# Cross-attention scores from stacked high and low halves of q, turned by DMA, with the output product two tiles behind

## The diff under test

- The q product gives q by rows (12 matmuls of 512 columns, x as the stationary operand). ScalarE writes its high half twice and VectorE its low half once per head, beside 32 columns of zeros, into q_row; two transposing DMAs of 128x1024 turn that into queries (per head 128 rows: high, high, low, zeros).
- The keys are stored per head as 96 rows (high, low, high), brought there by 12 DMAs before the tiles. The score of a head is one matmul with 96 contraction rows and 77 columns: 16 per tile in place of 12 of 308 columns.
- The high and low halves of x are transposed by one DMA of 128x1024 instead of two of 128x512. The normalised x carries its scale already, so its low half is a plain subtraction.
- The output product and what follows it (o_high, o_low, gate, residual) run two tiles behind the scores (the residual three); orders on all engines change accordingly, and w_out moves from VectorE to GpSimd.

The diff, cut to its core (the first tile's and the last tile's own orders are mostly left out):

```diff
-Q_JOB, OT_JOB, WO_JOB = range(3)
+Q_JOB, WO_JOB, OT_JOB = range(3)
 TURNED = 2 * 16
+
+PLACES = ("h", "h", "l")
+STACK = len(PLACES) * DH
+KEYS_STACKED = 4 * len(PLACES) * 16
...
-        Kh, Kl = (sb(n, [P, BATCH, GROUPS, GK], F16) for n in ("Kh", "Kl"))
+        keys = sb("keys", [STACK, 4, GROUPS * BATCH * KEYS], F16)
+        q_row = sb("q_row", [P, HEADS * P], F16)
+        q_parts = q_row[:].rearrange("p (h s d) -> p h s d", s=P // DH, d=DH)
+        queries = sb("queries", [P, HEADS, P], F16)
...
-            def turn_weight(u):
+            def turn_weight_high(u):
                 sp.wait_ge(wT_hi, u + 1)
                 sp.dma_start_transpose(by_chunk(Fh[:, u * D:(u + 1) * D]), w_h).then_inc(w_turned, 16)
+
+            def turn_weight_low(u):
                 sp.wait_ge(wT_lo, u + 1)
                 sp.dma_start_transpose(by_chunk(Fl[:, u * D:(u + 1) * D]), w_l).then_inc(w_turned, 16)
 
             def turn_x(t):
                 sp.wait_ge(q_ps, t)
-                sp.wait_ge(xT_hi, t + 1)
-                sp.dma_start_transpose(by_chunk(xTh[:]), x_h).then_inc(x_turned, 16)
                 sp.wait_ge(xT_lo, t + 1)
-                sp.dma_start_transpose(by_chunk(xTl[:]), x_l).then_inc(x_turned, 16)
-
+                sp.dma_start_transpose(by_chunk(xT[:].rearrange("p s n -> p (s n)")), K["zTh"][:].rearrange("p s n -> p (s n)")).then_inc(x_turned, 16)
+
+            def turn_q(t):
+                sp.wait_ge(q_lo, t + 1)
+                for h in range(2):
+                    wait_past(sp, scores, 2 * t - 1 + h)
+                    heads = slice(h * HEADS // 2, (h + 1) * HEADS // 2)
+                    sp.dma_start_transpose(queries[:, heads, :], q_row[:, heads.start * P:heads.stop * P]).then_inc(q_turned[h], 16)
+
+            def stack_keys(place):
+                half = {"h": kTh, "l": kTl}["hlh"[place]]
+                for i in range(4):
+                    sp.dma_start(keys[place * DH:(place + 1) * DH, i, :], half[i * DH:(i + 1) * DH, :]).then_inc(keys_stacked, 16)
+
+            sp.wait_ge(keys_hi, 2)
+            stack_keys(0)
+            stack_keys(2)
+            sp.wait_ge(keys_lo, 2)
+            stack_keys(1)
+            turn_q(0)
             load(2)
-            for t in range(TILES):
+            load(3)
+            turn_q(1)
+            turn_x(2)
+            turn_weight_high(0)
+            turn_weight_low(0)
+            for t in range(1, TILES):
+                turn_weight_high(t)
+                if t + 2 < TILES:
+                    turn_x(t + 2)
+                if t + 1 < TILES:
+                    turn_q(t + 1)
+                if t == TILES - 2:
+                    sp.wait_ge(w_x_done, TILES)
+                    load_unit(LAST_UNIT, 1)
+                turn_weight_low(t)
                 if t + 3 < TILES:
                     load(t + 3)
-                if t == 0:
-                    turn_x(2)
-                turn_weight(t)
-                if 0 < t < TILES - 2:
-                    turn_x(t + 2)
-                if t == TILES - 3:
-                    sp.wait_ge(w_x_done, TILES)
-                    load_unit(LAST_UNIT, 1)
             sp.wait_ge(w_turned, TURNED * TILES)
...
             def row_rstd(t, a):
+
+                share, eps = (K["share"], K["eps"]) if is_tile(t, TILES) else (x_share, x_eps)
                 pool.wait_ge(squares_summed, t - 1)
-                nc.gpsimd.tensor_tensor(var[:, a, :], square_sum[:, a, :], K["share"][:], ALU.mult).then_inc(var_done, 1)
+                nc.gpsimd.tensor_tensor(var[:, a, :], square_sum[:, a, :], share[:], ALU.mult).then_inc(var_done, 1)
...
+                nc.gpsimd.tensor_scalar(w_out[:, a, :], w_scale[:], X_SCALE if is_tile(u, Z_JOB) else W_SCALE, None,
+                                        ALU.mult).then_inc(w_out_done, 1)
...
             def step(t, a, j):
                 norm = not isinstance(t, int) or t + 3 <= TILES
                 weight_divide(t + 1, 1 - a)
+                if past(t, 3):
+                    residual(t - 3)
                 pool.wait_ge(w_abs_done, t + 2)
-                if past(t, 2):
-                    residual(t - 2)
+                if norm:
+                    row_mean(t + 3, 1 - a)
                 weight_round(t + 1, 1 - a, t + 3 if norm else None)
-                if norm:
-                    row_rstd(t + 3, 1 - a)
-
-            over_tiles(pool, step, tail=2)
+
+            over_tiles(pool, step, head=2, tail=2)
...
             def keys_high(bank):
-                act.wait_ge(zeroed, 2)
                 act.wait_ge(keys_ps, bank + 1)
-                for g in (2 * bank, 2 * bank + 1):
-                    for i in range(4):
-                        rows = slice(DH * i, DH * i + DH)
-                        ps = key_block(key_banks[bank][rows], g).rearrange("p (b k) -> p b k", k=KEYS)
-                        nc.scalar.activation(Kh[rows, :, g, i * KEYS:(i + 1) * KEYS], ps, ACT.Copy,
-                                             scale=K_SCALE / (C_SCALE * W_SCALE)).then_inc(keys_hi, 1)
+                nc.scalar.activation(kTh[:, bank_keys(bank)], key_banks[bank][:, 0:2 * BATCH * KEYS], ACT.Copy,
+                                     scale=K_SCALE / (C_SCALE * W_SCALE)).then_inc(keys_hi, 1)
...
-                nc.scalar.activation(x_h, xn[:, a, :], ACT.Copy, scale=X_SCALE).then_inc(xT_hi, 1)
+                    act.wait_ge(x_turned, 16 * (t - 2))
+                nc.scalar.activation(x_h, xn[:, a, :], ACT.Copy).then_inc(xT_hi, 1)
 
             def q_high(t, a, r):
                 act.wait_ge(q_ps, t + 1)
-                nc.scalar.activation(qTh[:, a, :], ring[r][:], ACT.Copy, scale=Q_FACTOR).then_inc(q_hi, 1)
+                if is_tile(t, 0):
+                    act.wait_ge(zeroed, 1)
+                else:
+                    act.wait_ge(q_turned[1], 16 * t)
+                if is_tile(t, 1):
+                    act.wait_ge(q_turned[0], 16)
+                nc.scalar.activation(q_parts[:, :, 0:2, :], by_head(ring[r]).unsqueeze(2).broadcast_to([P, HEADS, 2, DH]),
+                                     ACT.Copy, scale=Q_FACTOR).then_inc(q_hi, 1)
...
             def step(t, a, j):
...
                     norm = not isinstance(t, int) or t + 3 <= TILES
-                    weight_high(t)
                     if not isinstance(t, int) or t + 2 <= TILES:
                         row_apply(t + 2, a)
                     if ahead(t, 2):
                         x_row_high(t + 2, a)
-                    weight_abs(t + 1)
-                    exp(t, 0)
                     if norm:
                         row_sum(t + 3, 1 - a, j + 1 + a)
+                    weight_high(t)
+                    exp(t, 0)
+                    if past(t, 2):
+                        o_high(t - 2, slot(1 - a, OT_JOB))
+                    weight_abs(t + 1)
                     q_high(t + 1, 1 - a, slot(a, Q_JOB))
-                    o_high(t - 1, slot(a, OT_JOB))
                     p_high(t, 0)
                     if norm:
                         row_square(t + 3, 1 - a)
                     exp(t, 1)
-                    gate(t - 1, slot(a, WO_JOB))
                     p_high(t, 1)
+                    if past(t, 2):
+                        gate(t - 2, slot(a, WO_JOB))
...
             def x_row_low(t, a):
                 dve.wait_ge(xT_hi, t + 1)
-                if not is_tile(t, 2):
-                    dve.wait_ge(x_turned, TURNED * (t - 2))
-                nc.vector.scalar_tensor_tensor(out=x_l, in0=xn[:, a, :], scalar=X_SCALE, in1=x_h,
-                                               op0=ALU.mult, op1=ALU.subtract).then_inc(xT_lo, 1)
+                nc.vector.tensor_tensor(x_l, xn[:, a, :], x_h, ALU.subtract).then_inc(xT_lo, 1)
...
             def q_low(t, a, r):
                 dve.wait_ge(q_hi, t + 1)
-                nc.vector.scalar_tensor_tensor(out=qTl[:, a, :], in0=ring[r][:], scalar=Q_FACTOR, in1=qTh[:, a, :],
+                nc.vector.scalar_tensor_tensor(out=q_parts[:, :, 2, :], in0=by_head(ring[r]), scalar=Q_FACTOR, in1=q_parts[:, :, 0, :],
                                                op0=ALU.mult, op1=ALU.subtract).then_inc(q_lo, 1)
...
+                wait_past(dve, w_out_done, u)
...
-                wait_past(dve, w_q_done, u - 1)
-                nc.vector.tensor_scalar(w_out[:, a, :], w_scale[:], X_SCALE if is_tile(u, Z_JOB) else W_SCALE, None,
-                                        ALU.mult).then_inc(w_out_done, 1)
...
             def step(t, a, j):
-                first = is_tile(t, 0)
-                weight_amax(t + 1, 1 - a, j + a)
-                weight_scale(t + 1)
-                weight_inverse(t + 1, 1 - a)
-                if not first:
-                    p_low(t - 1, 1)
+                if is_tile(t, 0):
+                    first_step(t, a, j)
+                    return
+                p_low(t - 1, 1)
                 softmax_max(t, 0)
                 softmax_shift(t, 0)
-                if not first:
```

(270 more changed lines are left out.)

74 lines of the change are left out of this document (40 added, 34 removed).

## The program it belongs to

```python
# x [2, 2048, 512], ctx [2, 77, 512], 16 heads of 32
q = heads(layernorm(x) @ Wq) * 32 ** -0.5
k, v = heads(ctx @ Wk), heads(ctx @ Wv)
scores = einsum('bhqd,bhkd->bhqk', q, k) + (1 - mask) * finfo.min
out = einsum('bhqk,bhkd->bhqd', softmax(scores), v)
x = x + tanh(g_xattn) * (merge_heads(out) @ Wo)
h = silu(fp4_linear(layernorm(x), w_gate)) * fp4_linear(layernorm(x), w_up)
x = x + tanh(g_ffn) * fp4_linear(h, w_down)
# fp4_linear quantises both operands to FP4 in blocks of 16, then multiplies
```

## Baseline

| | |
|---|---|
| time, median of 3 runs | 1091.13 us (1089.55 to 1092.09) |
| the profiled execution's own time | 1091.52 us |
| its span | 1089.7 us |
| PE, PEld busy | 1034.8 us (95%), 603.3 us (55%) |
| DVE, ACT, POOL busy | 905.2 us (83%), 531.0 us (49%), 470.8 us (43%) |
| from 200 to 300 us (attention): PE, PEld, DVE, ACT, POOL busy | 97.10, 77.04, 90.19, 80.11, 81.13 us |
| the same stretch: granted clock, DMA share, GB/s | 1.00, 0.48, 104 |
| from 500 to 600 us (feed-forward): PE, PEld, DVE, ACT, POOL busy | 100.00, 48.01, 84.14, 36.95, 29.76 us |

### One profiled run, no edit

The page is one execution under the profiler, slowest core; times in us unless marked ns, Lnnn a source line. Parts: engine busy times, 40 slices in busy tenths (PEclk is TensorE's granted clock), DMA queues, the critical chain, the costliest instruction groups (busy, mean ns, idle before and its releaser), DMA issues.

```text
span 1089.7 us, 21399 instructions
## 1 busy us (share of the span) xinstructions
PE 1034.8 (95%) x7384; PEld 603.3 (55%) x7384; DVE 905.2 (83%) x1591; ACT 531.0 (49%) x961; POOL 470.8 (43%) x625
## 2 busy tenths in 40 slices
PE   3789999999999787999999999999999999999998
PEld 3677777777777543444444444444444444444444
DVE  6888988988989758787888788788878887887867
ACT  5678787787787443343333334333433333343221
POOL 4478878878778522222233233223222232332120
PEclk9999999999999998999999999999999999999999
DMA  6263443553433102223223222322232232223214
GB/s 220 58 108 88 116 105 88 111 104 96 109 88 82 30 10 46 47 55 66 63 46 70 57 56 46 72 65 46 57 66 60 46 72 58 52 46 72 65 37 83
DMA packets 211667, 77.97 MB, mean 72 GB/s; under 512 B 195739, under 2 KB 198043, under 8 KB 211637
## 3 DMA queue, kind: packets, MB, share of 16 engines
q1 hardware_dynamic: 210917, 77.49, 32.1%
q10 hardware_dynamic: 720, 0.09, 0.1%
HBM read 21.71 MB, written 8.39 MB: 28 GB/s over the span
## 4 chain that ended last, share of the span: by engine, by line
PE 60%; DVE 1%; ACT 1%; POOL 1%; issue 0%; DMA 0%; SPq 0%; ACTq 0%; DVEq 0%; POOLq 0%
PE down_ps L1611 20%; PE gate_ps L1588 20%; PE up_ps L1588 20%; PE late_ps L1628 1%; DMA hTl<-h_l 0%; DVE h_neg L1427 0%; ACT squares L1273 0%; ACT z L1279 0%; DVE z_x L1383 0%; DVE h_x L1421 0%; POOL f_rstd L1220 0%; ACT h_h L1308 0%; ACT row L1269 0%; DVE z_amax L1369 0%; SPq L1174 0%
## 5 line engine op out<-in xcount | busy, mean ns | idle before, releaser
L1233 POOL TENSOR_TENSOR h_q<-h_neg,h_nscale 128x768 f32<-128x768 f32 (+1 forms) x62 | 99.8, 1609 | 323.3 <-DVE h_neg L1427 323.3
L1588 PE MATMUL gate_ps<-Fh,zTh 128*128 128x512 f16 (+1 forms) x384 | 139.3, 363 | 3.4 <-ACT silu L1296 2.3
L1588 PE MATMUL up_ps<-Fh,zTh 128*128 128x512 f16 (+1 forms) x384 | 139.4, 363 | 2.1 <-DVE h L1404 2.1
L1296 ACT ACTIVATE silu<-gate_ps 128x512 f32<-128x512 f32 (+1 forms) x96 | 53.5, 557 | 178.4 <-PE gate_ps L1588 178.2
L1588 PE MATMUL gate_ps<-Fh,zTl 128*128 128x512 f16 (+1 forms) x384 | 139.4, 363 | 0.0
L1588 PE MATMUL gate_ps<-Fl,zTh 128*128 128x512 f16 (+1 forms) x384 | 139.4, 363 | 0.0
L1588 PE MATMUL up_ps<-Fl,zTh 128*128 128x512 f16 (+1 forms) x384 | 139.4, 363 | 0.0
L1588 PE MATMUL up_ps<-Fh,zTl 128*128 128x512 f16 (+1 forms) x384 | 139.3, 363 | 0.0
L1404 DVE SCALAR_TENSOR_TENSOR h<-up_ps,silu 128x512 f32<-128x512 f32 (+1 forms) x96 | 62.1, 646 | 87.3 <-PE up_ps L1588 86.4
L1611 PE MATMUL down_ps<-Fh,hTh 128*128 128x512 f16 x341 | 130.0, 381 | 4.1 <-DMA hTl<-h_l 4.1
L1611 PE MATMUL down_ps<-Fl,hTh 128*128 128x512 f16 x341 | 130.0, 381 | 0.0
(11 more groups left out here) (223 smaller groups left out, 2702.1 us busy)
## 6 DMA issues: line engine op xcount, KB each, us to landing
w_raw<-in_units SPq DMA_DIRECT2D x33, 256.0 KB, 2.6
X<-in_x SPq DMA_DIRECT2D x32, 256.0 KB, 3.1
out_x<-X SPq DMA_DIRECT2D x32, 256.0 KB, 2.3
X<-in_Wk SPq DMA_DIRECT2D x2, 512.0 KB, 8.0
X<-in_Wq SPq DMA_DIRECT2D x2, 512.0 KB, 9.5
X<-in_Wv SPq DMA_DIRECT2D x1, 1024.0 KB, 10.5
X<-in_Wo SPq DMA_DIRECT2D x1, 1024.0 KB, 11.1
hTh<-h_h SPq DMA_TRANSPOSE x34, 3.7
```

The source lines that it names most:

```text
L1233: nc.gpsimd.tensor_tensor(blocks(h_q[:, halves[i]]), blocks(h_neg[:, halves[i]]), block_scalars(h_nscale[:, half_blocks[i]], half_blocks[i ...
L1296: nc.scalar.activation(silu[:, i, 0:width(c)], gate_ps[i][:, 0:width(c)], ACT.Silu, scale=1 / (X_SCALE * W_SCALE)).then_inc(S["silu"], 1)
L1588: last = nc.tensor.matmul(dst[:, 0:width(c)].rearrange("p (u n) -> p u n", n=P), x[:, a, at], w[:, units + first:units + first + count, k, :],
```

## Forecast, written ahead of the run

A loop through q's transposing DMAs was to bound the tile at 9.6 us: 0.7 us less on 30 tiles, 22 us, against about 5 at the start and 2 at the end; 15 us less, 1075 us, range 1060 to 1094.

## On the chip

Slower: a run takes 5.0% more time than it did.

The change makes the kernel slower: 1146.24 us (median, 1145.84 to 1147.14) against 1091.61 us, ratio 1.0501 (95% interval 1.0488 to 1.0514). The forecast was 1075 us and faster.

The account below looks back on a forecast made before the run.

Parts of the forecast that it names:

- TensorE's saving: Attention, TensorE: sixteen 77-column score matmuls take 0.5 to 0.9 us against 1.57, saving 0.7 to 1.0 us a tile, to about 9.4.
- ScalarE's extra for q's doubled high half: Attention, ScalarE: writing twice the elements in q's high half costs about 0.4 us more, still under 9.2 us a tile.
- The loop from q to the next score: Attention: q_low ends 5.8 us in, transposes land in about 3.1, score takes 0.5; closes at 9.4 to 9.7 us, setting the tile.
- The feared way to a slower kernel: Attention DMA engines: doubled transposed blocks land q 1.5 us later, loop 10.6 us, kernel about 1105 us; slower overall given 0.14.
- VectorE's floor: Attention, VectorE: losing w_out and part of x's scaled subtraction saves 0.3 to 0.4 us, leaving about 9.2 us a tile.
- Start and end: Around the attention tiles: about 5 us lost on keys and q DMAs before the first score, 2 us on a last output product.

## Looking back

### Why the prediction of a faster kernel was wrong

**The main cause.** The change puts the load of the next x and weight unit at the end of SyncE's iteration, behind the new transposes of q, and on ScalarE puts the row sum of that x ahead of the exponentials too (it already stood ahead of q's high half). Load, row sum, q, q's transposes and the next load then wait for each other in a ring of 12.2 us a tile, where a tile took 10.38 us before. The kernel took 1146.24 us; with only the loads moved to the start of SyncE's iteration it took 1084.34 us, 0.7% less than the 1091.9 us of the kernel before beside it. Cutting the ring on ScalarE instead, by taking the row sum behind q's high half with all DMA issues as they were, gave 1098.21 us. The changed kernel's own trace holds a third sign: its last two tiles, for which no load is waited for any more, take 9.73 and 9.65 us, while the mean tile is 12.04.

**TensorE's saving: right, at its upper end.** Sixteen score matmuls of 77 columns in place of twelve of 308 were to save 0.7 to 1.0 us a tile. Eight of them take 0.45 us in the trace. The matmuls with the values take 0.21 us each and start 0.05 us apart, so some 0.16 us of the 0.45 is drain; that leaves 0.6 us a tile against 1.57 us counted at start distances, an estimate of 1 us saved. TensorE's busy time says much the same: 97.10% of 10.38 us a tile before and 92.02% of 9.96 us with the early loads, 10.1 and 9.2 us. The saving made TensorE idle, since it no longer set the tile. ScalarE's extra for q's doubled high half was sized right too: 0.4 us forecast, 597 to 1009 ns measured.

**The loop from q to the next score: right in size, wrong as the limit.** It was forecast to close at 9.4 to 9.7 us and to set the tile. With the loads moved to the front, q's low half ended 5.45 us after the tile's first maximum (forecast 5.8) and the transposes landed in 3.3 us (forecast 3.1); with half a microsecond for the score that makes 9.3 us. (The low half of the weights, 0.6 us, no longer stands ahead of q's low half on VectorE.) The tile took 9.96 us, set by VectorE, and the scores waited for the queries once in 16 tiles, 0.2 us. In the changed kernel neither mattered: the ring is longer than both, and from 200 to 362 us no score waited for the queries there. The step that failed is this one, "the new limit": it followed q forward to the score and never asked what stands behind q's transposes in SyncE's program order. The diff had it, `load(t + 3)` moved from the first place of the iteration to the last, and the row sum from behind the first exponentials to ahead of them.

**The feared way to a slower kernel: not what happened.** The prediction feared that twice the transposed blocks fill the DMA engines and q lands 1.5 us late, for 1105 us. The kernel was slower, but q landed in 3.3 us at a DMA share of 0.58, and still in 3.3 us at 0.74 in the kernel with the early loads. The order of the issues cost the time, not their volume.

**VectorE's floor: 9.2 us forecast, 9.9 measured.** With the early loads VectorE is busy 95.7 of 100 us. Half a microsecond of the miss is one instruction, the scale of the weight blocks: 182 ns before, 679 ns in both the changed kernel and the one with early loads (groups from 200 to 362 us, before and with early loads):

```profile
L732 DVE TENSOR_SCALAR w_scale<-w_amax 128x32 f32<-128x32 f32 x15 | 2.7, 182 | 0.5
```

```profile
L779 DVE TENSOR_SCALAR w_scale<-w_amax 128x32 f32<-128x32 f32 x16 | 10.9, 679 | 0.6
```

The other 0.2 us is a saving that was sized too high: 0.3 to 0.4 us forecast, while w_out freed 0.12 us and x's low half went from 883 to 853 ns. The scale runs in full overlap with GpSimd's subtraction and ends with it. Timelines of VectorE and of GpSimd, in the kernel with the early loads:

```profile
287.53 0.69 DVE L779 TENSOR_SCALAR w_scale<-w_amax 128x32 f32<-128x32 f32 x1
```

```profile
286.90 1.28 POOL L422 TENSOR_TENSOR w_x<-w_x,w_abs 128x512 f32<-128x512 f32 x1
```

GpSimd ends at 288.18 and VectorE at 288.22. The Trainium skill, SBUF — State Buffer, section "SBUF: two separate sides", says that VectorE and GpSimd share one pair of ports, which one of them holds for a whole instruction while the other waits, where VectorE's instruction runs in a mode that uses two ports, or reads two operands from SBUF against a GpSimd instruction that reads SBUF. The two ends, 0.04 us apart, agree with that; in which mode the scale ran, no run here shows.

**Start and end.** Forecast were 5 us lost at the start and 2 us at the end. With the early loads tile 3 began 2.9 us later than before (79.21 against 76.34) and the way from tile 31 to the feed-forward stage was 1.7 us longer (23.05 against 21.35). The 28 tiles between gained 28 x (10.38 - 9.96) = 11.8 us, and the feed-forward stage took 0.7 us more. 11.8 - 2.9 - 1.7 - 0.7 = 6.5 us, the difference of the two profiled spans (1089.7 and 1083.2); the medians differ by 7.6 us. In the changed kernel as it was, the start cost 7.8 us, the end 0.7 and the tiles 46.4.

**What stays open.** With one transpose fewer ahead of the loads the kernel took 1122.66 us; the ring alone gave 1110. Its quiet tiles follow the ring (11.1 us), but four long ones with late loads aren't explained. With the row sum moved behind q's high half, GpSimd and ScalarE wait for each other about 0.9 us a tile; whether that loop or VectorE sets its 10.45 us isn't shown.

### What to carry to other kernels

A queue that issues in program order is an engine like the others: for every transfer, ask what stands ahead of it in the queue and what those wait for, then follow the transfer to its first reader and that reader's queue until the chain either ends or comes back. A prefetch must be issued before the transfers that wait for this iteration's results; behind them it is no prefetch. When all engines show idle time in a steady loop and no transfer lands late, look for such a ring, and cut it at one link to prove it. Look at what the cut itself delays: taking the row sum late opened the ring but made GpSimd wait for it, and 14 us stayed.

### What the runs showed of the hardware

- The issue of a transposing DMA costs SyncE about the same for 1024 columns as for 512: two of 128x1024 took 2.61 us, one of 128x512 1.20 us (timeline of the changed kernel). Merging two transposes saves an issue; the merged one lands later (3.1 us after its issue, 2.4 to 2.5 for each of the two before).
- How long a VectorE instruction takes can depend on which GpSimd instruction it falls on: with ScalarE's row sum moved, which shifts GpSimd's work, the weight scale went from 679 back to 181 ns, and the low half of the weights from 680 to 1468 ns.
- ScalarE's 1024 elements of q's two high halves took 1.01 us, against 0.60 us for 512.
